# First layers' weights loaded and checked in two lots, and the steps from attention to the MLP in another order

**Profile.** One profiled execution on the slowest core, in us unless ns is written; L12 is line 12 of the kernel. 1 busy time (PEld: TensorE's weight loads), 2 busy tenths in 40 slices (PEclk: granted clock), 3 DMA queues, 4 the chain that ended last, 5 costly groups with the idle time before them and its releaser, 6 DMA issues.

```text
span 394.9 us, 6146 instructions; the slowest of 8 cores (388.8 to 394.9 us)
## 1 busy us (share of the span) xinstructions
PE 351.6 (89%) x2264; PEld 160.4 (41%) x2264; DVE 234.4 (59%) x535; ACT 278.9 (71%) x331; POOL 23.4 (6%) x48
## 2 busy tenths in 40 slices
PE   2569888999999999999999999999416999999994
PEld 1344322323333223323333233232003788888883
DVE  4686289654696554565693361006679695765446
ACT  2539689899999999999999999999503541211221
POOL 2001000101000001000000000420500000000000
PEclk9978999999999999999999999999957999999999
DMA  7502956949648679358537525799592000000001
GB/s 194 178 3 90 174 100 151 189 153 177 164 111 177 185 153 196 109 125 157 117 107 110 128 65 112 147 314 317 158 316 87 1 2 0 0 2 0 1 5 56
DMA packets 35406, 47.72 MB, mean 121 GB/s; under 512 B 10079, under 2 KB 25774, under 8 KB 35370
## 3 DMA queue, kind: packets, MB, share of 16 engines
q1 hardware_dynamic: 29610, 27.92, 33.8%
q0 software_dynamic: 5088, 18.75, 15.4%
q10 hardware_dynamic: 672, 0.59, 0.6%
HBM read 30.91 MB, written 14.45 MB: 115 GB/s over the span
## 4 chain that ended last, share of the span: by engine, by line
PE 65%; DVE 13%; DMA 10%; issue 5%; ACT 4%; POOL 1%; SPq 1%; DVEq 0%; ACTq 0%; POOLq 0%
PE PS L735 22%; PE PS L727 16%; PE PS L920 15%; DMA h_r<-in_mlp 4%; PE PS L903 4%; DVE bits L825 3%; ACT PB L779 2%; DMA KSD<-khl 2%; DMA qTb<-qb 2%; PE PS L514 2%; PE PS L505 2%; DMA xo<-in_xo 1%; PE PS L556 1%; SPq L668 1%; PE PS L524 1%
## 5 line engine op out<-in xcount | busy, mean ns | idle before, releaser
L779 ACT ACTIVATE PB<-PS 128x1024 f32<-128x1024 f32 x256 | 238.1, 1067 | 7.8 <-PE PS L727 6.8
L735 PE MATMUL PS<-PB,values 128*17 128x512 f32 x1024 | 134.8, 598 | 1.1 <-ACT PB L779 0.9
L727 PE MATMUL PS<-QSL,KSL 49*128 49x512 f32 x512 | 98.9, 457 | 3.9 <-ACT PB L779 3.1
L727 PEld LDWEIGHTS PS<-QSL,KSL 49*128 49x128 f32 x512 | 41.8, 185 | 117.9 <-ACT PB L779 113.7
L968 ACT ACTIVATE hf_r<-PS,s 128x512 f32<-128x512 f32 x16 | 10.8, 689 | 45.9 <-PE PS L920 45.9
L735 PEld LDWEIGHTS PS<-PB,values 128*17 128x17 f32 x1024 | 17.0, 95 | 38.9 <-issue 35.8
L920 PE MATMUL PS<-hidden_b_r,h_r 128*128 128x512 f32 x128 | 29.3, 390 | 0.0
L920 PE MATMUL PS<-hidden_a_r,h_r 128*128 128x512 f32 x128 | 29.2, 389 | 0.0
L608 DVE CAST khl<-PS 128x512 fp32r<-128x512 f32 x15 | 10.4, 691 | 31.6 <-PE PS L514 26.3
L599 DVE SCALAR_TENSOR_TENSOR xq<-PS,mx,alpha 128x256 f32<-128x256 f32 x32 | 13.9, 479 | 22.1 <-PE PS L505 21.9
L825 DVE TENSOR_TENSOR bits<-bits,h_r 128x512 int32<-128x512 int32 x32 | 22.1, 690 | 6.9 <-issue 4.6
(11 more groups left out here) (159 smaller groups left out, 306.2 us busy)
## 6 DMA issues: line engine op xcount, KB each, us to landing
h_r<-in_mlp POOLq DMA_DIRECT2D x16, 512.0 KB, 12.7
KSD<-khl SPq DMA_DIRECT2D x30, 256.0 KB
KSL<-KSD SPq DMA_DIRECT2D x30, 256.0 KB, 5.2
VSD<-values POOLq DMA_DIRECT2D x8, 544.0 KB, 4.2
KSL<-KSD SPq DMA_DIRECT2D x30, 128.0 KB, 5.6
w_r<-in_mlp POOLq DMA_DIRECT2D x6, 512.0 KB, 8.5
xg<-in_x POOLq DMA_DIRECT2D x5, 512.0 KB, 7.3
xg<-in_x SPq DMA_DIRECT2D x3, 512.0 KB, 4.5
```

Of the source, the lines that this page charges most:

```text
L727: ins = pe.matmul(PS[:, 2 * slot + e, :], KSL[r, key_slot, kt % 16 * P:(kt % 16 + 1) * P], QSL[r, g, :], start=True, stop=True, tile_posit ...
L735: ins = pe.matmul(ACC[i * 32:i * 32 + VW, :], V17[:, TQ * g + 2 * e + odd, unit, :], probs[odd][:, e * QW:(e + 1) * QW], start=unit == 0, ...
L779: act.activation(PB[:, pair % RING, :], PS[:, slot:slot + 2, :].rearrange("p a b -> p (a b)"), ACT.Exp).then_inc(probs_ready, 1)
```

**Starting point.**

| | us |
|---|---|
| median of 3 runs | 396.81 |
| profiled execution, its own time | 396.97 |
| its span (slowest core, core 2) | 394.9 |
| spans of the 8 cores | 388.8 to 394.9 |
| busy: TensorE / ScalarE / VectorE | 351.6 / 278.9 / 234.4 |
| mean granted clock of TensorE, by core | 0.964 to 0.972 |

**Reference program.**

```python
proj = quant4(x) @ ternary_weight(Wqkv).T + b        # q, k, v are all views of proj
q, k = rotary(q), rotary(k)
att  = einsum(q @ U, k @ U) / sqrt(16)               # 16 heads, 4096 x 4096
y    = softmax(att) @ v
x1   = layernorm(x + quant4(y) @ ternary_weight(Wo).T)
h = silu(x1 @ w1.T * s1) * (x1 @ w2.T * s2)
h = gelu(h @ h1.T * t1)
h = gelu(h @ h2.T * t2)
out = layernorm(x1 + h @ w3.T * s3)
```

**Change tried.** FIRST_LOT names two of the four loads of w12 and three of the eight of h1; GpSimd issues them once the last group's values are stored and the buffers below them are free, and the others at the place of before. The 24 checks are made in another order (the ten of the first lot first), in units 1 and 9 of the last group. The last group's accumulator is copied and transposed in two halves. In the tail, a tile of y is projected when the next has been turned, VectorE's steps on x1 are interleaved by tile, with two reciprocals of two columns instead of four of one, and the check of the sums comes behind them.

```diff
--- before.py
+++ after.py
@@ -45,7 +45,10 @@
 W_AT = [0, 2 * DC * HID, 2 * DC * HID + HC * HID, 2 * DC * HID + 2 * HC * HID, MLP_COLS]
 CHECK = 512
 CHECKED_EARLY = 24
-CHECKED_AT = {3: (0, 8), 6: (8, 13), 9: (13, 18), 12: (18, 24)}
+
+FIRST_LOT = ((0, 1), (0, 1, 3))
+FIRST_PIECES = sum(len(_p) for _p in FIRST_LOT)
+CHECKED_AT = {1: (0, 10), 9: (10, 24)}
 CHECKED_BY, FLAG_BY, BRANCH_AT = 10, 12, 6
 
 
@@ -253,6 +256,7 @@
         scaled, few_ready, hi_saved, lo_ready, k_direct = (sem("scaled"), sem("few_ready"), sem("hi_saved"), sem("lo_ready"),
                                                            sem("k_direct"))
         k_out = [sem(f"k_out{i}") for i in range(2)]
+        first_lot_in, acc_half_saved = sem("first_lot_in"), sem("acc_half_saved")
         k_in = [[sem(f"k_in{k}_{i}") for i in range(2)] for k in range(2)]
         q_out, q_in, v_out = [sem(f"q_out{i}") for i in range(2)], [sem(f"q_in{i}") for i in range(2)], sem("v_out")
         scores_ready, probs_ready, sums_done, acc_saved = (sem("scores_ready"), sem("probs_ready"), sem("sums_done"),
@@ -551,8 +555,13 @@
             elif what == WT:
                 ins = ternary_turn_pe(pe, 1, bank)
             elif what == FO:
-                pe.wait_ge(acc_saved, g + 2)
+                if g < G - 1:
+                    pe.wait_ge(acc_saved, g + 2)
+                else:
+                    pe.wait_ge(acc_half_saved, 1)
                 for t in range(TQ):
+                    if g == G - 1 and t == TQ // 2:
+                        pe.wait_ge(acc_saved, g + 2)
                     ins = pe.transpose(bank[:, t * P:(t + 1) * P], accS[:, t * P:(t + 1) * P], ident[:, :])
             ins.then_inc(setup_full, 1)
 
@@ -795,7 +804,11 @@
                     v.wait_ge(sums_done, n + 1)
                     if g:
                         v.wait_ge(setup_full, USE[FO, 0, g - 1] + 1)
-                    v.tensor_copy(accS[:, :], ACC).then_inc(acc_saved, 1)
+                    start = 0
+                    if g == G - 1:
+                        start = QW // 2
+                        v.tensor_copy(accS[:, 0:start], ACC[:, 0:start]).then_inc(acc_half_saved, 1)
+                    v.tensor_copy(accS[:, start:QW], ACC[:, start:QW]).then_inc(acc_saved, 1)
                 for work, g, i in VECTOR_AT.get(n, ()):
                     if work == ROTATE:
                         rotate_keys(v, s, g, i)
@@ -814,13 +827,18 @@
 
 
         pieces = [(k, n) for k in range(4) for n in range((W_AT[k + 1] - W_AT[k]) // CHECK)]
+        first_lot = [(k, n) for k, n in pieces if k < 2 and n // 2 in FIRST_LOT[k]]
+        pieces = first_lot + [piece for piece in pieces if piece not in first_lot]
 
         def check_dve(v, s, t, m, some):
 
             for k, n in some:
                 if (k, n) == pieces[0]:
                     v.wait_ge(bits_set, 1)
-                weights_there(v, t, k)
+                if (k, n) in first_lot:
+                    v.wait_ge(first_lot_in, 16 * FIRST_PIECES)
+                else:
+                    weights_there(v, t, k)
                 s.settle()
                 s.did(v.tensor_tensor(bits[:, :], bits[:, :], m["weights"][k][:, n * CHECK:(n + 1) * CHECK].bitcast(I32),
                                       ALU.bitwise_or))
@@ -861,7 +879,32 @@
                 eng.dma_start(m["weights"][k][:, c:c + 1024],
                               a["mlp"][:, W_AT[k] + c:W_AT[k] + c + 1024]).then_inc(t["w_in"][k], 16)
 
+        def load_pieces(eng, k, some, came):
+
+            for n in some:
+                eng.dma_start(exact_tail["weights"][k][:, 1024 * n:1024 * (n + 1)],
+                              a["mlp"][:, W_AT[k] + 1024 * n:W_AT[k] + 1024 * (n + 1)]).then_inc(came, 16)
+
+        def load_first_layers(pool):
+
+
+            store_values(pool, G - 1)
+            pool.wait_ge(x_used, TURN[G - 1] + 1)
+            pool.wait_ge(setup_full, USE[PR, 1, G - 1] + 1)
+            pool.wait_ge(k_in[(G - 2) % 2][1], 64 * ((G - 2) // 2 + 1))
+            load_pieces(pool, 0, FIRST_LOT[0], first_lot_in)
+            load_pieces(pool, 1, FIRST_LOT[1], first_lot_in)
+
+            for i in range(2):
+                pool.wait_ge(k_out[i], 32 * G)
+            for k in range(2):
+                load_pieces(pool, k, [n for n in range(4 * k + 4) if n not in FIRST_LOT[k]], fast["w_in"][k])
+
         def weights_there(pe, t, k):
+            if t is fast and k < 2:
+                pe.wait_ge(first_lot_in, 16 * FIRST_PIECES)
+                pe.wait_ge(t["w_in"][k], 16 * (4 * k + 4 - len(FIRST_LOT[k])))
+                return
             pe.wait_ge(t["w_in"][k], (W_AT[k + 1] - W_AT[k]) // 1024 * 16 + 16 * (k == 2))
 
 
@@ -872,16 +915,26 @@
             w12, wh, w3, hidden, x1T = m["w12"], [None, m["h1"], m["h2"]], m["w3"], (m["hidden_a"], m["hidden_b"]), m["x1T"]
             x1, qy, yTb = m["x1"], m["qy"], m["yTb"]
             NP = 2 if m["exact"] else 1
-            for i in range(TQ):
+            def turn_y(i):
                 pe.wait_ge(t["qy_ready"], i + 1)
                 for c in range(DC):
                     ins = pe.transpose(yT_bank(i)[:, c, :], qy[:, i, c * P:(c + 1) * P], identb[:, :])
                 ins.then_inc(t["yT_ready"], 1)
-            for i in range(TQ):
+
+            def project_y(i):
                 pe.wait_ge(t["yT_saved"], i + 1)
                 for c in range(DC):
                     ins = pe.matmul(PS[:, i, 0:D], yTb[:, i * DC + c, :], sgn[:, 1, c, :], start=c == 0, stop=c == DC - 1)
                 ins.then_inc(t["o_ready"], 1)
+
+            turn_y(0)
+            turn_y(1)
+            project_y(0)
+            turn_y(2)
+            project_y(1)
+            turn_y(3)
+            project_y(2)
+            project_y(3)
 
             turned = yTb[:, 0:QW // P, :].rearrange("p a b -> p (a b)")
             keep_warm(pe, PS[:, 7, :], turned, 10)
@@ -947,11 +1000,24 @@
                 for i in range(TQ):
                     act.wait_ge(t["yT_ready"], i + 1)
                     act.copy(yTb[:, i * DC:(i + 1) * DC, :], yT_bank(i)).then_inc(t["yT_saved"], 1)
-                deviations(0)
-                for i in range(TQ):
+
+                def deviation(i):
+                    act.wait_ge(t["var_ready"], i + 1)
+                    act.activation(rs[:, 0, i:i + 1], mv[:, i, 1:2], ACT.Sqrt, bias=epsc[:, :]).then_inc(t["std_ready"], 1)
+
+                def high(i):
                     act.wait_ge(t["x1T_ready"], i + 1)
                     act.copy(x1T[:, 0, :, i * P:(i + 1) * P], x1T_bank(i)).then_inc(
                         t["x1T_high"] if exact else t["x1T_split"], 1)
+
+                deviation(0)
+                deviation(1)
+                deviation(2)
+                deviation(3)
+                high(0)
+                high(1)
+                high(2)
+                high(3)
                 table(ACT.Silu)
                 for o in range(HC):
                     act.wait_ge(t["l1_ready"], o + 1)
@@ -1014,27 +1080,73 @@
 
         def tail_x1_dve(v, t, m, s):
 
-            x1 = m["x1"]
-            for i in range(TQ):
+            x1, x1T, done = m["x1"], m["x1T"], {}
+
+            def settle(what, i):
+                v.wait_ge(s.sem, done[what, i])
+
+            def did(what, i, ins):
+                s.did(ins)
+                done[what, i] = s.n
+
+            def scaled(i):
                 v.wait_ge(t["o_ready"], i + 1)
-                s.did(v.scalar_tensor_tensor(x1[:, i, :], PS[:, i, 0:D], ma[:, 2, i:i + 1], alpha[:, 1, :], ALU.mult, ALU.mult))
-            scaled = s.n - TQ
-            for i in range(TQ):
-                v.wait_ge(s.sem, scaled + i + 1)
-                s.did(v.tensor_tensor(x1[:, i, :], x1[:, i, :], xo[:, i, :], ALU.add))
-            added = s.n - TQ
-            for i in range(TQ):
-                v.wait_ge(s.sem, added + i + 1)
-                s.did(v.bn_stats(st[:, i, :], x1[:, i, :]))
-                if i:
-
-                    v.wait_ge(s.sem, s.n - 1)
-                    v.bn_aggr(mv[:, i - 1, :], st[:, i - 1, :]).then_inc(t["var_ready"], 1)
-            s.settle()
-            v.bn_aggr(mv[:, TQ - 1, :], st[:, TQ - 1, :]).then_inc(t["var_ready"], 1)
-            for i in range(TQ):
-                norm_tile(v, t, s, 0, x1, i, t["x1_ready"])
-
+                did("scaled", i, v.scalar_tensor_tensor(x1[:, i, :], PS[:, i, 0:D], ma[:, 2, i:i + 1], alpha[:, 1, :],
+                                                        ALU.mult, ALU.mult))
+
+            def added(i):
+                settle("scaled", i)
+                did("added", i, v.tensor_tensor(x1[:, i, :], x1[:, i, :], xo[:, i, :], ALU.add))
+
+            def moments(i):
+                settle("added", i)
+                did("moments", i, v.bn_stats(st[:, i, :], x1[:, i, :]))
+
+            def variance(i):
+                settle("moments", i)
+                v.bn_aggr(mv[:, i, :], st[:, i, :]).then_inc(t["var_ready"], 1)
+
+            def inverses(i):
```

(55 more changed lines are left out.)

**Predicted.** VectorE, with its weight checks, was taken to bound the kernel where the change acts. Checks -9.5 us, tail -1 and contention +1 summed to -9.5: from 396.8 to 387.3 us, range 385.0 to 390.5.

**Effect.** The edit saved 1.3% of the run time.

The changed kernel took 392.44 us (median of 4 runs, 391.83 to 393.4) beside 397.49 us of the kernel before in the same runs: ratio 0.9872, 95% interval 0.9844 to 0.9901. The gain is about 5 us where 9.5 us had been forecast. The profiled execution took 392.5 us; its slowest core is core 5 with a span of 390.2 us (before: core 2, 394.9 us). Two executions of the last experiment took 426.1 and 435.2 us, with a granted clock of 0.81 to 0.90 on one half of the chip where the others show 0.95 or more, and are left out of its numbers.

A forecast was written before the change was run, and what follows sets the result against it.

The forecast's parts named there:

- What bounded the stretch: End of attention: VectorE's weight checks hold the accumulator's copy to 292.71 us, though TensorE ends at 282.1; 10.6 us on path.
- the one on contention: Last group of attention: early loads meet the store and load of its keys, delaying attention's end; 1 us charged.
- the strongest way to a slower kernel: Last keys delayed until TensorE stalls over 10 us, second lot late too: 399 us; slower by over 1% given 0.01.
- the forecast's 9.5 us for the checks: End of attention: checks done between 279 and 283 us, accumulator's copy at about 283 instead of 292.71; 9.5 us gained.
- 1 us for the steps behind them: From accumulator's copy to first layer: first step 0.4 us sooner, reciprocals and half copy 0.3 us each; 1 us gained.
- the idle DMA before 237 us: Ahead of the last keys' store: idle DMA was held to speak against the slower outcome of 399 us.
- The second lot: Seven weight loads issued at the old time, 252.39 us: in after 16 us, at 268 us, at worst about 272.
- The tail: The 15.3 us from accumulator's copy to first layer: shortened by little, as VectorE is nearly always busy; 1 us gained.
- The MLP: The layers behind the tail: TensorE's and unchanged.

The follow-up runs named there:

- the last experiment: The changed kernel with its five early loads waiting for the last group's first key store to land; 398.17 us, ratio 0.9987 to the kernel before.

**Why the gain was half of the forecast.**

**The main cause.** The kernel became 5.05 us faster (397.49 to 392.44 us) where 9.5 us had been forecast. The change took VectorE's weight checks off the path, as forecast, but its early weight loads made attention itself about 5 us longer, half of what that was worth. Five loads of 512 KB, issued at 230 us, kept the DMA engines full until about 243 us. The store of the last group's keys, issued at 237.0 us on another queue, was in only at 246.7 us instead of 242.2 (8.2 to 9.8 us by core, before 5.4 us on every core); the keys' load waits for it, and TensorE stood for 4.5 us on the slowest core (2.0 to 4.5 us by core; at most 0.9 us before). With the same five loads issued at the old time and all else as changed, the store took 5.4 us again, the wait was at most 1.0 us on every core and the last sum ended at 283.0 us instead of 288.5. With three early loads instead of five the waits were at most 1.3 us, and the kernel was at least as fast: ratio 0.9815 to the kernel before (0.9782 to 0.9848), against 0.9872 of the change (0.9844 to 0.9901).

**What bounded the stretch**, VectorE's checks ahead of the last copy of the accumulator, was read rightly: before, TensorE's last sum ended at 282.1 us and the copy of the accumulator came at 292.71, behind sixteen checks. With the loads put back to the old time the copy was at 290.80, again behind the checks; in the changed kernel the checks were done at 283.4 us and VectorE waited 5.2 us for TensorE.

**The step that failed** is the one on contention: "the early lot meets the store and load of the last group's keys; I charge 1 us". The collision was named, also as the strongest way to a slower kernel, and its price was wrong: 1 us was charged where it cost almost 5. The start of the last group moved by 5.1 us (mean over the cores, 252.37 to 257.45). With this in place of the 1 us, the forecast's 9.5 us for the checks and 1 us for the steps behind them give -9.5 - 1 + 5.1 = -5.4 us, against -5.05 us measured. That it comes so close is partly luck: 0.4 of the 5.1 us was there already when the key store was issued, and the steps behind the copy gave 0.4 us more than forecast. Counted from the issue of that store, the last group began after 16.3 us before, 21.0 us in the changed kernel, 16.3 us with the loads at the old time and 16.5 us with three of them, so the five early loads cost 4.7 us. Two things were left out of the price. First, the early lot's own time: 512 KB took about 1.9 us, so that five loads behind the store of the values end at 243 us, 6 us past the issue of the key store; the profile before had the rate (236 GB/s between 250 and 266 us with the weights' loads under way, or 2.2 us for each of these loads), and the idle DMA before 237 us that I leaned on has room for two or three loads (an estimate, from 233.5 us, where the store of the values is through, to the first packets of the key store at about 238 us in the kernel before). Second, the clock: on the six cores whose waits were 2.7 to 4.5 us TensorE's granted clock fell to 0.50, 1.2 of 2.4 GHz, which made 1.0 to 2.6 us more; on the slowest core the first unit (a step of TensorE in attention) took 3.0 instead of 1.65 us. On the two cores whose waits were 2.0 and 2.5 us the clock stayed at 1.00, and these have the two shortest spans (384.9 us each). The Trainium skill, "TensorE: Matmul & The Clock Gate", Part 1: The HAM clock gate, names the same two levels and an array that is throttled when idle; this trace agrees, with 0.50 and 1.00.

**The second lot** came later than forecast as well, with its last load in at 275.28 us instead of 268 to 272: it is issued behind the last key stores, and these had slipped with the first, so that it was issued at 256.80 us instead of 252.39. The time from issue to arrival, 18.5 us for seven loads, was 2.6 us each, a little above the estimate of 2.25. This cost nothing in the end, since TensorE's end came later still. Where TensorE's end came sooner it did bind: with three early loads and nine in the second lot the last copy follows the checks on every core.

**The tail** (the steps from the copy of the accumulator to the first layer) was sized well: 13.9 us instead of 15.25, so 1.35 us where 1 us was forecast. The tail's changes alone, with checks and loads as before, made it 14.22 us, ratio 0.9977 (0.9956 to 0.9998). The remaining 0.3 us, which I had not counted, goes with the last transposes: in the kernel before and in the run with the tail alone TensorE idled 11.45 and 9.6 us ahead of them and four took 1.09 and 1.08 us, in the changed kernel it idled 0.63 us and they took 0.68.

**The MLP** (the layers behind it) was unchanged, as forecast: 64 matmuls of the first layers 14.75 us against 14.77, the next 192 in 43.52 us in both.

**How the two queues meet.** In the changed kernel no packet of the key store is recorded between 238 and 242 us while the weights' queue moved 0.59 and 0.61 MB in each 2 us. I had thought in shares of bandwidth; the store stood still instead. When the early lot was issued right behind that store, beside the load of the keys, the load took until 259 us and the store of the second half 13.6 to 17.2 us by core instead of 5.5 to 7.6, TensorE waited 5.3 to 7.3 us, and no gain was measured (ratio 0.9987, 0.9961 to 1.0013). The Trainium skill, "DMA: Bandwidth & Descriptors", Queues, rings and completion order, says that each DMA engine takes turns between the queues it has work for, packet by packet. The run with the lot behind the store agrees with it in that both queues move in the same stretches (250 to 252 us: 0.22 MB of keys beside 0.28 MB of weights); the four microseconds without a packet of the store show no such turns, though the store had been issued at 237.0 us. What is shown is that the store came late with the early lot and on time without it; why it stood still is left open.

**What to carry to other kernels.**

A load that is moved into an idle stretch of the DMA must be over before the next transfer that an engine waits for is issued: take its size and the rate that this kernel's own rows show for such loads, and cut the lot to that. Charge a late transfer in a lockstep stage in full, chain and all (the store, the load that waits for it, the next store), and what the lower clock costs behind a wait as long as those that let it fall in the trace. Do not stop at the engine that was waited for: with five loads TensorE set the last copy, with three the checks did. When a lot is too large, a smaller one may keep the gain: three loads early did at least as well as five (ratios 0.9815 and 0.9872, intervals that just meet) and better than none (0.9915). Four were not tried.

**What the runs showed of the hardware that I had not expected.**

- Traffic of the hardware queue did not get a share beside a full software queue of weights: for 4 us no packet of a 512 KB store was recorded, and it landed 4.5 us late. In another place both queues moved together, and the same kind of store took 13.6 to 17.2 us instead of 5.5 to 7.6.
- A core that waited 2.5 us kept the clock at 1.00 and one that waited 2.7 us fell to 0.66 in the mean of the next 5 us. The clock made that wait about 1 us dearer, and waits of 3.6 to 4.5 us dearer by 1.4 to 2.6 us.
